# The last two attention groups phase by phase, their third phases beside the first feed-forward group, and a tile normalization with less on VectorE

**Trace summary.** The page is one execution under the profiler, slowest core; times in us unless marked ns, Lnnn a source line. Parts: engine busy times, 40 slices in busy tenths (PEclk is TensorE's granted clock), DMA queues, the critical chain, the costliest instruction groups (busy, mean ns, idle before and its releaser), DMA issues.

```text
span 1250.5 us, 26029 instructions; the slowest of 8 cores (1239.6 to 1250.5 us)
## 1 busy us (share of the span) xinstructions
PE 1109.9 (89%) x8474; PEld 845.3 (68%) x8474; DVE 856.5 (68%) x1551; ACT 741.0 (59%) x1179; POOL 227.2 (18%) x392
## 2 busy tenths in 40 slices
PE   2986899999999999999997647899898989898977
PEld 0555688888889888888886435566565656565533
DVE  4216636464556758586746999989798989798940
ACT  4127546667553736556333766868585868586841
POOL 0015002111024535454420110000010101000111
PEclk9989799999999999999999888989898999898989
DMA  8458677968636886858394010201202020301012
GB/s 255 157 172 270 228 234 206 294 191 298 194 116 165 249 211 193 284 186 273 123 220 142 36 52 2 61 2 43 51 20 75 18 77 18 77 18 51 18 68 84
DMA packets 86958, 169.74 MB, mean 136 GB/s; under 512 B 33452, under 2 KB 50511, under 8 KB 86824
## 3 DMA queue, kind: packets, MB, share of 16 engines
q1 hardware_dynamic: 79184, 146.61, 39.9%
q10 hardware_dynamic: 7640, 21.47, 4.8%
HBM read 132.12 MB, written 29.64 MB: 129 GB/s over the span
## 4 chain that ended last, share of the span: by engine, by line
PE 54%; DVE 15%; issue 12%; ACT 11%; DMA 5%; SPq 1%; POOL 1%; DVEq 1%; ACTq 0%; POOLq 0%
PE ps_a L615 13%; PE ps_a L616 13%; PE ps_a L617 13%; PE ps_o L664 5%; PE ps_m L683 4%; DVE hpre L1019 4%; ACT sc_a L1297 3%; DVE sc_a L1000 2%; DMA o_t<-r_hbm 2%; ACT hq_b L1319 2%; DVE sc_a L1008 2%; DVE rmax L1063 1%; ACT hact L1308 1%; DVE hq_i L1046 1%; PE ps_tr L521 1%
## 5 line engine op out<-in xcount | busy, mean ns | idle before, releaser
L683 PE MATMUL ps_m<-r1qg,w1q 128*128 128x258 bf16 x2048 | 267.0, 287 | 35.5 <-DVE hpre L1019 35.5
L683 PEld LDWEIGHTS ps_m<-r1qg,w1q 128*128 128x128 fp8e4 x2048 | 208.0, 102 | 96.7 <-issue 42.7
L664 PE MATMUL ps_o<-w2q,hq_b 128*128 128x512 fp8e4 x1024 | 240.8, 383 | 1.6 <-ACT hq_b L1319 1.6
L1297 ACT ACTIVATE sc_a<-hpre,s_convb,s_cw 128x256 f32<-128x256 f32 x256 | 139.0, 590 | 84.2 <-DVE hpre L1019 82.0
L664 PEld LDWEIGHTS ps_o<-w2q,hq_b 128*128 128x128 bf16 x1024 | 101.3, 99 | 104.7 <-issue 6.7
L615 PE MATMUL ps_a<-X_hi,Win_hi 128*128 128x256 bf16 (+1 forms) x512 | 140.2, 274 | 23.0 <-DVE Win_lo L751 23.0
L615 PE MATMUL ps_a<-pB_h,WD_hi 128*128 128x256 bf16 (+1 forms) x512 | 141.2, 276 | 10.8 <-DVE WD_lo L751 10.3
L615 PE MATMUL ps_a<-X_hi,Wout_hi 128*128 128x256 bf16 (+1 forms) x512 | 140.2, 274 | 3.8 <-DVE X_lo L974 2.5
L616 PE MATMUL ps_a<-pB_l,WD_hi 128*128 128x256 bf16 (+1 forms) x512 | 141.6, 276 | 0.0
L617 PE MATMUL ps_a<-pB_h,WD_lo 128*128 128x256 bf16 (+1 forms) x512 | 141.2, 276 | 0.0
L616 PE MATMUL ps_a<-X_lo,Win_hi 128*128 128x256 bf16 (+1 forms) x512 | 140.6, 275 | 0.0
(11 more groups left out here) (142 smaller groups left out, 1929.2 us busy)
## 6 DMA issues: line engine op xcount, KB each, us to landing
stream<-w1t_f SPq DMA_DIRECT2D x64, 512.0 KB, 6.9
stream<-w2t_f SPq DMA_DIRECT2D x64, 512.0 KB, 5.3
stream<-xo_fm SPq DMA_DIRECT2D x16, 520.0 KB, 5.9
stream<-xq_fm SPq DMA_DIRECT2D x16, 520.0 KB, 4.7
xtm<-x_tm ACTq DMA_DIRECT2D x16, 512.0 KB
r_hbm<-ab ACTq DMA_DIRECT2D x16, 512.0 KB
o_t<-r_hbm SPq DMA_DIRECT2D x16, 512.0 KB, 4.0
out_tm<-o_t SPq DMA_DIRECT2D x16, 512.0 KB, 2.8
```

The lines of the kernel that those rows point to most:

```text
L664: mm = pe.matmul(ps_o[:, nh * 512:(nh + 1) * 512], hq_b[g % 2][:, c * GW + si * 128:c * GW + si * 128 + 128], w2q[:, c * H + nh * 512:c * ...
L683: mm = pe.matmul(ps_m1[n % 2][:, i * 512:i * 512 + HW], w1q[:, c * DH + m * 128:c * DH + m * 128 + 128], r1qg[L % 2][:, c * RQW + 1:c * RQ ...
L1297: a.activation(sc_a[n % 2][:, i * GW:(i + 1) * GW], hpre[n % 2][:, i * HW + 1:i * HW + 1 + GW], AF.Identity, bias=s_convb[:, m:m + 1], sca ...
```

**Timings so far.**

- time, median of 3 runs: 1249.48 us (1247.48 to 1251.56)
- profiled execution: 1252.01 us, span of the slowest core 1250.5 us
- busy share: TensorE, VectorE, ScalarE, GpSimd: 89%, 68%, 59%, 18%
- TensorE in the 40 slices, 31.3 us each: 2986899999999999999997647899898989898977
- VectorE in the same slices: 4216636464556758586746999989798989798940
- one eviction (L1019), one conv tap on VectorE (L1000, L1008), one running maximum (L1063): 687 ns; 491 and 476 ns; 680 ns
- of a tile's normalization on VectorE beside feed-forward, 725 to 890 us: each pass (L878, L885), the quantization (L913): 1.27 us, 0.80 us
- first matmul of feed-forward, w1 (L683): starts at 666.9 us

**Reference program.**

```python
xp = x @ W_in + b_in
Bx = (xp @ W_B + b_B) @ B_mat
ig, fg = sigmoid(xp @ W_ig + b_ig), sigmoid(xp @ W_fg + b_fg)
hs = scan(h = fg_t * h + ig_t * bx_t)
y = tanh(hs @ C_mat + (xp @ W_D + b_D))
y = layernorm(y @ W_out + b_out + xp)
x = layernorm(x + y)
h = silu(depthwise_conv1d(bit_linear(x, w1)))    # int8 rows, ternary weights
x = layernorm(x + bit_linear(h, w2))
# x: (4, 4096, 1024) float32, w1: (4096, 1024), w2: (1024, 4096)
```

**Modification.**

- The last two groups run phase by phase in turn: first phase of 6, of 7, second of 6, of 7, third of 6, of 7. Group 7 puts its intermediate halves into other buffers.
- The feed-forward stage starts after the second phase of group 7. Each of its first 16 steps (group 0) has one of the 16 third-phase chunks ahead of its first matmul, with two PSUM banks for these chunks, and a lower PSUM range for the even steps of group 0.
- Tiles 12 to 16 now go down the ladder in steps 8 to 31, from step 8 with two places of the ladder in a step.
- In all tiles the second pair of VectorE statistics and the VectorE quantization go: the sum comes with the instruction before, the sum of squares from a ScalarE Square, and rounding is two ScalarE passes with a large constant.
- The second weight matrix is made ternary in 7 of 8 slots instead of 6 of 8, from 8 slots earlier.

```diff
-    k = 6 * p + m - 1
-    if p >= 0 and 1 <= m <= 6 and k < 2 * NU:
+    k = 7 * p + m - 3
+    if p >= 0 and m < 7 and 0 <= k < 2 * NU:
         return "t2", 1 + k // NU, k % NU
     return None
 
 
-T2_SLOT = 24 + 2 * NU
+T2_SLOT = 16 + 2 * NU
...
+NSLOT = 24 * NAG
+TAIL = 24 * (NAG - 2)
+FS = NSLOT - 16
+def slot_chunk(slot):
+    if slot < TAIL:
+        return slot // 24, slot // 8 % 3, slot % 8
+    k = (slot - TAIL) // 8
+    return NAG - 2 + k % 2, k // 2, slot % 8
+def phase_end(g, ph):
+    if g < NAG - 2:
+        return 24 * g + 8 * (ph + 1)
+    return TAIL + 16 * ph + 8 * (g - NAG + 2) + 8
+XO_AT, GATE_AT = {}, {}
+for _g in range(1, NAG):
+    _x, _t = (24 * _g - 14, 24 * _g - 4) if _g < NAG - 1 else (TAIL + 1, TAIL + 12)
+    XO_AT[_x], XO_AT[_x + 2] = (_g, 0), (_g, 1)
+    GATE_AT[_t] = _g
...
+TILE_AT = {24 * (g + 1) + 9 * i: 2 * g + i for g in range(NAG - 2) for i in range(2)}
+TILE_AT.update({NSLOT - 8 + 9 * i: 2 * (NAG - 2) + i for i in range(NT - 2 * (NAG - 2))})
+def tile_piece(place, off):
+    return TILE_AT.get(place - off)
+def step_places(i):
+    return (FS + i,) if i < 8 else (FS + 2 * i - 8, FS + 2 * i - 7)
+LADDER_STEPS = 2 * NP
...
+    ps_below = psum(st_d, "ps_below", [128, 3072])
+    ps_ts = psum(st_d, "ps_ts", [128, 1024])
...
+    def attn_bank(slot):
+        return slot % 4 if slot < FS else slot % 2
+    def xp_bufs(g):
+        return (X_hi[0], X_lo[0]) if g == NAG - 1 else (pB_h, pB_l)
+    def y_bufs(g):
+        if g < NAG - 2:
+            return X_hi[g % 2], X_lo[g % 2]
+        return (X_hi[1], X_lo[1]) if g == NAG - 2 else (pB_h, pB_l)
+    def m1_bank(n):
+        return ps_ts if n < NP and n % 2 == 0 else ps_m1[n % 2]
...
+        if n == 0:
+            pe.wait_ge(dq_cp, 1)
+        if n == 1:
+            pe.wait_ge(y_ev, 8 * NAG)
+        if n == NP:
+            pe.wait_ge(z_ev, 8 * NAG)
...
-        pe.wait_ge(z_ev, 8 * NAG)
...
-            if tile_piece(NSLOT + i, 0) is not None:
-                pe_transposes(pe, tile_piece(NSLOT + i, 0))
+            if i < NP:
+                pe_chunk(pe, FS + i)
+            if i < LADDER_STEPS:
+                for place in step_places(i):
+                    if tile_piece(place, 0) is not None:
+                        pe_transposes(pe, tile_piece(place, 0))
...
-            if p == DQP and L + 1 < NG:
-                pe_dq(pe, L + 1)
+            if i == NP or L >= 1 and p == DQP and L + 1 < NG:
+                pe_dq(pe, 1 if i == NP else L + 1)
...
             v.scalar_tensor_tensor(t_s[0:e, :], t_s[0:e, :], lc[0:e, 1:2], xtm[0:e, :],
-                                   OP.mult, OP.add).then_inc(lad_v, 1)
-        t = tile_piece(slot, 4)
-        if t is not None:
-            e, b = tile_rows(t), LV * t
-            v.wait_ge(lad_v, b + 5)
-            for h in range(2):
-                v.bn_stats(bst[1][0:e, h * 6:(h + 1) * 6], t_s[0:e, h * 512:(h + 1) * 512]
-                           ).then_inc(lad_v, 1)
-            v.wait_ge(lad_v, b + 7)
-            v.bn_aggr(mv[1][0:e, :], bst[1][0:e, :].rearrange("p (c s) -> p c s", c=2)
-                      ).then_inc(lad_v, 1)
+                                   OP.mult, OP.add, accum_out=lc[0:e, 12:13]
+                                   ).then_inc(lad_v, 1)
...
-            v.wait_ge(lad_g, LG * t + 12)
-            if t >= 1:
-                v.wait_ge(lad_a, LA * t)
-            v.tensor_scalar(q_i[0:e, :], t_s[0:e, :], mv[1][0:e, 0:1], lc[0:e, 11:12],
-                            OP.subtract, OP.mult).then_inc(lad_v, 1)
...
+            if i < NP:
+                dve_slot(v, FS + i)
...
             if i < LADDER_STEPS:
-                dve_tile(v, NSLOT + i)
+                for place in step_places(i):
+                    dve_tile(v, place)
...
+        t = tile_piece(slot, 5)
+        if t is not None:
+            e = tile_rows(t)
+            a.wait_ge(lad_g, LG * t + 4)
+            if t >= 1:
+                a.wait_ge(r1_st, 16 * t)
+            a.activation(ab[0:e, :], t_s[0:e, :], AF.Square, bias=lc[0:e, 4:5],
+                         accum_out=lc[0:e, 13:14]).then_inc(lad_a, 1)
...
+        t = tile_piece(slot, 9)
+        if t is not None:
+            e = tile_rows(t)
+            a.wait_ge(lad_g, LG * t + 11)
+            a.wait_ge(lad_a, LA * t + 3)
+            a.activation(t_s[0:e, :], ab[0:e, :], AF.Identity, bias=s_rnd[0:e, 0:1],
+                         scale=lc[0:e, 10:11]).then_inc(lad_a, 1)
         t = tile_piece(slot, 10)
         if t is not None:
             e = tile_rows(t)
-            a.wait_ge(lad_v, LV * t + 11)
+            a.wait_ge(lad_a, LA * t + 4)
             a.wait_ge(r1q_st, 16 * (t + 1))
-            a.activation(q_b[0:e, :], q_i[0:e, :], AF.Copy).then_inc(lad_a, 1)
+            a.activation(q_b[0:e, :], t_s[0:e, :], AF.Identity, bias=s_rnd[0:e, 1:2]
+                         ).then_inc(lad_a, 1)
...
-        t = tile_piece(slot, 5)
+        t = tile_piece(slot, 4)
+        if t is not None:
+            e = tile_rows(t)
+            gp.wait_ge(lad_v, LV * t + 5)
+            gp.tensor_scalar(lc[0:e, 4:5], lc[0:e, 12:13], -1.0 / H, None, OP.mult
+                             ).then_inc(lad_g, 1)
+        t = tile_piece(slot, 6)
         if t is not None:
             e, b = tile_rows(t), LG * t
-            gp.wait_ge(lad_v, LV * t + 8)
-            gp.tensor_scalar(lc[0:e, 2:3], mv[1][0:e, 1:2], EPS, None, OP.add
+            gp.wait_ge(lad_a, LA * t + 1)
+            gp.tensor_scalar(lc[0:e, 2:3], lc[0:e, 13:14], 1.0 / H, EPS, OP.mult, OP.add
```

More of the change, by code:

```diff
@@ L23 @@
 GM = 80
+ROUND = 1.5 * 2.0 ** 23
 AW = 256
@@ L95, in build_stream @@
     s += [("w", 1, c) for c in range(8)]
[L96 to L99, removed]
+    for slot in range(8, NSLOT):
+        if slot in XO_AT:
+            s.append(("xo",) + XO_AT[slot])
         if slot < 16:
@@ L210, in build_nc @@
     s_mhalf = at("small", "s_mhalf", [128, 1])
+    s_rnd = at("small", "s_rnd", [128, 2])
     acol = [at("small", f"acol{i}", [128, 8]) for i in range(2)]
@@ L254, in build_nc @@
     ab = at("ladder", "ab", [128, H])
-    q_i = at("ladder", "q_i", [128, H], I16)
     q_b = at("ladder", "q_b", [128, H], BF16)
@@ L286, in build_nc @@
     st_c.close()
+    st_d = contextlib.ExitStack()
+    ps_below = psum(st_d, "ps_below", [128, 3072])
+    ps_ts = psum(st_d, "ps_ts", [128, 1024])
+    st_d.close()
     c_early = sem("c_early")
@@ L330, in build_nc @@
     pad_v = sem("pad_v")
+    rnd_v = sem("rnd_v")
     fin_v = sem("fin_v")
@@ L364, in build_nc @@
     NEARLY, NMID, NLATE = 4, 12, 2
-    LV, LA, LG = 11, 3, 12
+    LV, LA, LG = 7, 5, 11
     OC = 7
@@ L387, in wait_slot @@
             return
-        g, r = divmod(n - 4, 24)
-        ph, m = divmod(r, 8)
+        g, ph, m = slot_chunk(n - 4 if n < FS + 2 else n - 2)
         eng.wait_ge((xp_ev, y_ev, z_ev)[ph], g * 8 + m + 1)
+    def attn_bank(slot):
[8 more added lines that the diff above has]
+        return ps_ts if n < NP and n % 2 == 0 else ps_m1[n % 2]
     def wait_stream_done(eng):
@@ L397, in wait_attention @@
     def wait_attention(eng, ph):
-        eng.wait_ge(attn_mm, 24 * (NAG - 1) + 8 * (ph + 1))
+        eng.wait_ge(attn_mm, phase_end(NAG - 1, ph))
     def wait_ladder(eng):
@@ L596, in pe_chunk @@
     def pe_chunk(pe, slot):
-        g, r = divmod(slot, 24)
-        ph, m = divmod(r, 8)
+        g, ph, m = slot_chunk(slot)
         g0, w = agroup(g)
-        od = ps_a[:, (slot % 4) * 512:(slot % 4) * 512 + w]
+        b = attn_bank(slot)
+        od = ps_a[:, b * 512:b * 512 + w]
         wait_slot(pe, slot)
-        src_h, src_l = (pB_h, pB_l) if ph == 1 else (X_hi[g % 2], X_lo[g % 2])
+        src_h, src_l = ((X_hi[g % 2], X_lo[g % 2]), xp_bufs(g), y_bufs(g))[ph]
         for k in range(8):
@@ L640, in pe_stage_b @@
             pe_gates(pe, "xq", i)
-        for slot in range(8, NSLOT):
+        for slot in range(8, FS):
             pe_chunk(pe, slot)
@@ L644, in pe_stage_b @@
                 pe_transposes(pe, tile_piece(slot, 0))
-            g, r = divmod(slot, 24)
-            if r == 20 and g + 1 < NAG:
-                pe_gates(pe, "xo", g + 1)
+            if slot in GATE_AT:
+                pe_gates(pe, "xo", GATE_AT[slot])
             if slot == FIN_SLOT:
@@ L682, in pe_m1 @@
             for c in range(8):
-                mm = pe.matmul(ps_m1[n % 2][:, i * 512:i * 512 + HW],
+                mm = pe.matmul(m1_bank(n)[:, i * 512:i * 512 + HW],
                                w1q[:, c * DH + m * 128:c * DH + m * 128 + 128],
@@ L691, in pe_dq @@
         pe.wait_ge(lad_g, LG * (2 * g + 3))
+        if g == 1:
+            pe.wait_ge(h_ev, NP)
         if g >= 2:
@@ L796, in dve_start @@
         v.memset(s_mhalf[:], -0.5).then_inc(setup_v, 1)
+        v.memset(s_rnd[:, 0:1], ROUND).then_inc(rnd_v, 1)
+        v.memset(s_rnd[:, 1:2], -ROUND).then_inc(rnd_v, 1)
         v.memset(ab[:, 0:8 * GM], 0.0).then_inc(setup_v, 1)
@@ L876, in dve_tile @@
             if t >= 1:
```

(107 more changed lines are left out.)

**Estimate beforehand.** VectorE was taken to limit the 32 steps, TensorE steps 0 to 7. Terms 42.4 - 12 - 5 - 5 + 3 (start-up wait partly covered) = 23 us gained, less some 3, gave 1230 us, range 1215 to 1243.

**Effect.** The kernel now needs 0.7% more time.

The changed kernel takes 1258.05 us (median of 4 runs, 1257.04 to 1259.52) against 1248.64 us for the kernel before in the same job: ratio 1.007, 95% interval 1.0058 to 1.0083. It is 0.7% slower. The profiled execution spans 1257.9 us on the slowest core (1250.5 before).

The account below looks back on a forecast made before the run.

Parts of the forecast that it names:

- Removed: 42.4 us, the feed-forward stage begins at about 622 us.: Groups 6 and 7: their two third phases vanish as a stretch of their own, 2 x 21.2 = 42.4 us gained.
- VectorE limits the 32 steps; only in steps 0 to 7 does TensorE limit, for 5 us.: Feed-forward groups 0 and 1: VectorE sets the pace, except steps 0 to 7, where TensorE's chunk matmuls add 5 us.
- Net +12 us of VectorE work.: The 32 steps: evictions 7.8 us and tiles 12 and 13 11 us added, 7 us trimmed from tiles 14 to 16.
- 1 us of waiting on each of five tiles.: Tiles 12 to 16: two ladder places in a step leave less slack between engines, 5 us of VectorE waiting in all.
- Some 3 us where group 1 begins.: The step at which feed-forward group 1 begins: some 3 us taken off the summed gain of 23 us.
- The trimmed normalization: Tiles 14 to 16: 2.3 us less VectorE work each, 7 us in all; no gain in attention, where TensorE sets the pace.
- The strongest way to slower: Paired ladder places, 6 us of VectorE waiting a tile, and two chunk banks: 45 us, about 1259 us; slower given 0.05.

**Why the prediction was wrong.**

**The main cause.** The change takes 42 us of third-phase matmuls from ahead of the feed-forward stage and puts the same matmuls into its first 16 steps (the new order), where they don't fit: TensorE then has more to do than those steps lasted before, and becomes what they wait for. Then the tiles pushed behind them crowd the next 16 steps. Step 0 came 41.1 us earlier; steps 0 to 16 took 79.4 instead of 58.0 us (TensorE busy 74.1), steps 16 to 32 took 94.4 instead of 70.3 us, the next four 2.4 us more. That is 47.9 us back for 41.1, in a kernel that measured 1258.05 against 1248.64 us. The 24.1 us of steps 16 to 32 are 10.4 us more work on VectorE and 13.7 us more idling; by its list of waits it waited there 11.3 us for ScalarE and GpSimd in the tiles' pieces (none before) and 5.5 us for TensorE (3.7 before). With the tiles' passes cut to an eighth, in either order, the new order still gave back 27.9 us in the first 16 steps, with TensorE busy 73.06 of 73.30 us, and measured 1232.91 against 1228.38 us. In that pair the new order still had 7.5 us of waits in the tiles' pieces in steps 16 to 32 and the old order none, so that it shows what TensorE takes back, and not that the order would lose without those waits.

**"Removed: 42.4 us, the feed-forward stage begins at about 622 us."** Right. The second phases ended at 622 us, and the first eviction of feed-forward came at 627.9 instead of 669.0 us.

**"VectorE limits the 32 steps; only in steps 0 to 7 does TensorE limit, for 5 us."** This is the step that failed. Steps 0 to 8 gave back 9.0 us and steps 8 to 16 another 12.4 us, and with the tiles' passes short TensorE was busy through all 16 steps. A chunk and a first matmul take TensorE 4.4 us a step (the sixteen first matmuls of successive steps start at 643.30 and 647.69 us). VectorE's step I had put at 3.3 us by adding listed durations; evictions in the kernel before that have no tile piece beside them follow each other after 2.8 us (689.4, 692.2 us), because a listed duration reaches into the next instruction by about 0.1 us. With the chunk's eviction VectorE needs some 3.2 us of TensorE's 4.4. So an overlap can't save the third phases in full: by TensorE alone 16 steps need about 70 us, where the old order took 58.0 us with most of two tiles beside them, and 45.4 us with the tiles' passes short. The gain to sum up was the difference of two maxima, not 42 us less what VectorE gains in work.

**"Net +12 us of VectorE work."** The size was about right (busy 135.6 against 122.4 us over the 32 steps, 13 more), the place was not. VectorE has free time in group 0, most of it in steps 0 to 7, but no tile of these groups can begin before step 8, when group 6's third phase is complete. So the work falls on steps 8 to 31, and 10.4 us of the 13 on group 1.

**"1 us of waiting on each of five tiles."** Undersized. Over the 32 steps VectorE waited 9.1 us for ScalarE's Abs, over which it takes a tile's maximum (four times, up to 3.7 us), 3.8 us for the last ScalarE pass of the tile before and 1.7 us for GpSimd: 14.6 us, 2.9 a tile. Two places in a step put the maximum over Abs into the very step in which ScalarE does Abs behind its tap and SiLU. With Square and Abs moved to the head of ScalarE's step, the work unchanged, the kernel took 1249.05 us, 9 us less. Length counts too: with ScalarE's passes of these tiles over 128 columns, in the old places, the kernel took 1250.02 us, 8 us less, but 4.8 us of that wait remained. Both together were not run.

**"Some 3 us where group 1 begins."** About right: one wait of 3.8 us for the copy of group 1's scales (706.66 us), which ScalarE does behind Square and Abs; TensorE had the scales ready at about 705 us.

**A lead that I did not count.** Before, TensorE began the second-layer matmuls while VectorE was two steps behind. Both kernels make TensorE wait there until VectorE has done its last ladder piece. Now that is the last tile's reciprocal in step 30 (795.3 us): TensorE waits 8.6 us for it, and VectorE then waits 2.4 us for TensorE in step 32.

**The trimmed normalization** was a gain: with it alone the kernel took 1243.69 us (ratio 0.9953), and without it the new order took 1268.19 us. I had it as 7 us of VectorE work in the feed-forward steps; by itself it took 6.6 us of work from the first 32 steps (115.8 against 122.4 us) and 5.5 us from the time.

**The strongest way to slower**, at 0.05, gave about 1259 us by 6 us of waiting on each tile and by the two PSUM banks of the chunks tying TensorE to VectorE. The time came out so, but that is in part luck. The waits in the tiles' pieces were half of that size, 2.9 us a tile, and TensorE waited for a chunk's eviction once, 5.3 us ahead of step 16. The rest is what the forecast had at 5 us: TensorE's own work in steps 0 to 16, for which VectorE waited 14.1 us there (1.0 us before). Left open is what TensorE's slower answers after idling (last section) cost beyond VectorE's 5.5 us of waits for it in steps 16 to 32.

**What to carry to other kernels.**

When work of engine A is laid beside a stage that engine B limits, add up A's work in that stage too: the time saved is what the stage's maximum over the engines leaves, step by step, and here TensorE's 73 us in a stage of 58 us (42.4 us of third phases and 16 times 1.94 us of first matmuls) could have been added up beforehand. Ask as well what the moved work was hiding: the phases of the last group, which TensorE limited, were where VectorE did two tiles at no cost. Where pieces of a chain over several engines are packed closer than one to a step, the order within each engine's step can cost as much as the pieces themselves (here 9 us by order, 8 us by making ScalarE's passes short), and it is cheap to rearrange.

**What the runs showed of the hardware.**

GpSimd's pass over a tile (two inputs and the output in SBUF, 2.35 us) holds up VectorE's convolution taps, which also read two SBUF tensors. In the changed kernel:

```profile
712.56 2.35 POOL L1454 TENSOR_TENSOR xtm<-xtm,s_betb 128x1024 f32<-128x1024 f32 x1
```

```profile
712.36 0.70 DVE L1070 SCALAR_TENSOR_TENSOR hpre<-ps_m,dqs 128x516 f32<-128x516 f32 x1
712.97 2.63 DVE L1051 SCALAR_TENSOR_TENSOR sc_a<-hpre,s_cw,sc_a 128x256 f32<-128x256 f32 x2
715.51 0.87 DVE L1059 SCALAR_TENSOR_TENSOR sc_a<-hpre,s_cw,sc_a 128x256 f32<-128x256 f32 x2
```

The pair of taps takes 2.63 us and not 0.87; the eviction ahead of it, which reads PSUM and one SBUF tensor, keeps its 0.70 us although GpSimd's pass begins under it. With GpSimd's pass over 128 columns, in the new order with the tiles' passes short, the same pair took 1.07 us:

```profile
703.76 1.07 DVE L1051 SCALAR_TENSOR_TENSOR sc_a<-hpre,s_cw,sc_a 128x256 f32<-128x256 f32 x2
```

No view lists this as a wait: it shows as a long instruction. It happened four times beside feed-forward in the changed kernel, 5.9 us in all, and twice in the kernel before, 4.2 us; so it is 1.7 us of the 13 us by which VectorE's busy time grew. The Trainium skill (SBUF — State Buffer, "Who interferes with whom") says that a VectorE instruction with two SBUF inputs contends with a GpSimd instruction that reads SBUF; the trace agrees, with 2.63 against 1.07 us.

The granted TensorE clock in group 1 was 0.71 of full (0.83 before), a mean over stretches at its levels of 2.4 and 1.2 GHz; TensorE idled 47.4 of the 94.4 us there (27.4 of 70.3 before). The sixteen first matmuls of a step, 1.94 us in a busy stretch, took 3.47 us at the head of group 1, after 5.26 us of idling; from 700.9 to 704.5 us the granted clock was 0.55, and from 704.5 to 707.3 us it was 1.00:

```profile
700.94 3.47 PE L743 MATMUL ps_m<-r1qg,w1q 128*128 128x258 bf16 x16 [5.26 <-DVE zS L1031]
```
